# A top-64 attention kernel: the search for the 64th score works on exponentials, with a one-operand compare

## The chip, the cores and the metric

One core of a Trainium2 chip runs the whole program. The metric is the device time of one execution in microseconds, and where several are shown, their median. Engines are named as in the profile: PE multiplies matrices, DVE is the vector engine, ACT the scalar engine, POOL is GpSimd, SP issues transfers.

## What is computed

The program is a transformer of two layers on x of shape 32 x 256 x 128 in f32. The change touches the first attention alone:

```python
dots = jnp.einsum('bhid,bhjd->bhij', q, k) * SCALE
dots = jnp.einsum('bhij,hk->bkij', dots, pre_proj)
dots = jnp.where(causal[None, None], mask_value, dots)
kth = jax.lax.top_k(dots, TOPK)[0][..., -1:]
dots = jnp.where(dots < kth, mask_value, dots)
attn = jax.nn.softmax(dots, axis=-1)
attn = jnp.einsum('bhij,hk->bkij', attn, post_proj)
out = jnp.einsum('bhij,bhjd->bhid', attn, v)
```

There are 32 batches, 16 heads, 256 queries and 256 + 64 keys, the 64 being memory slots that every query sees. Of each row only the 64 largest scores are kept (TOPK = 64). After it come a layer norm, a channel mix, a second attention with 16 heads of 8 channels, and a layer of 8 experts, of which each token takes one.

## The kernel before

A batch takes 8 steps (STEPS), each for two heads of the first attention, so there are 256 steps. A step's scores S for two heads are 128 x 1024: for each head 192 columns for the first 128 queries and 320 for the second (COLS). There are four S buffers (AHEAD), one of exponentials E, one of marks work, two of probabilities Pr. The batches are pipelined: while one is in the first attention, the one before it is in the channel mix, the one before that in the second attention, and so on to the experts; the step functions of the five engines have this work written out by hand at fixed values of n. Nothing is planned at run time. Each engine works through its queue in order, and semaphores tie the queues together: wait_ge waits, and sem_inc, a queue instruction as well, takes back or gives.

The search for the 64th of step n runs through all engines.

- DVE, in the step n - 2: sum_sizes (L1043) adds the magnitudes of every second score. POOL then masks the diagonal (L507) and makes a first guess of a threshold from the sum (first_guess, L513).
- DVE, in the step n - 1: maxima (L1050). ACT, in the same step: count (L831) sums signs of S minus the guess. POOL's first_correction (L524 to L529) moves the guess, ACT counts again with the new one, and second_correction (L536, L538) gives the threshold. The aim is that the 64th is in the middle of the 16 values next under the threshold.
- DVE, in the step n: count_above (L970) compares S with the threshold, writes -2^118 where it is at or above it and 0 elsewhere, and adds these up; the instruction reads S and a broadcast column named taken. POOL's below (L484) adds S, which leaves the scores below the threshold. DVE's upper_eight (L980, L984) takes the eight largest of these out, lower_eight (L991) the next eight. rank_rows (L488 to L495) on POOL works out which of the 16 is the 64th, and by how much it is missed. PE adds the misses over the rows (L1593), and count_missed (L1024) and repair read the sum: if a row missed, all_eights (L1010, L1014) finds the 64th by eight rounds on DVE. choose_kth (L995 to L1000) picks it out.
- keep (L1063) compares S with the 64th, multiplies by E and adds up. E comes from exp_scores on ACT (L821), which needs E free (L818), given by POOL when keep is done. POOL's normalise (L554), in the step n + 1, divides; PE turns the probabilities (L1413), ACT copies them out (L712, PT), and PE multiplies them with the values (L1426).

The order within a step, as the queues have it, and around it:

- DVE: scores_copied, count_above for head 0, the maxima of the second attention (L958), sum_sizes, count_above for head 1, maxima, upper_eight for head 0, batch work, upper_eight for head 1, batch work, count_missed, lower_eight, repair, probs_wanted (waits for E and for Pr), choose_kth, keep, and flush, which waits for dve_did and sets it back to zero.
- POOL: probs_kept, spread_keys (L580, L583; in the steps 7 and 0 alone), below for head 0, first_correction, below for head 1, rank_rows, normalise, batch work, mask, second_correction, first_guess, batch work with the transfers of rows (L601, L625).
- ACT: scores_out (S), probs_out (PT), count with the guess, exp_scores, exp1 (L758) of the second attention, keys and values, batch work, probs1_out (E1T), count with the corrected guess.
- PE: project, batch work, turn_probs1 (L1448), scores, the sum of misses, scores1 (L1378), turn_probs, attend1 (L1461), attend.

## Time and profile before

| | |
|---|---|
| median of 3 runs | 4352.41 us (4341.83 to 4355.97) |
| the profiled execution's own time | 4354.92 us |
| its span, first to last instruction | 4353.1 us |
| mean granted clock of TensorE | 0.938 of full speed |
| instructions | 107127 |

The span is what the profile's views divide up; the time beside it is that of the same execution, 1.8 us more. Lines are those of the kernel before. A name such as PEq or DVEq is an engine's own queue, where semaphore instructions stand. In a timeline, a row is an instruction or a run of like ones, its two numbers are the start and the time from the first start to the last end, and brackets give the idle time before it and what ended it.

### The profile page before, as it was taken

How to read it: one execution, taken by the hardware profiler on the slowest of the kernel's cores; microseconds unless marked ns; L12 is line 12 of the kernel's file. 1: busy time of each engine (PE TensorE's matmuls, PEld its weight loads, DVE VectorE, ACT ScalarE, POOL GpSimd, SP SyncE). 2: the span in 40 equal slices, each digit the busy share in tenths (PEclk: the TensorE clock that was granted, in tenths of full speed). 3: DMA queues.
4: the chain of work that ended last, by engine and by line, in shares of the span. 5: the costliest groups of instructions: out<-in, count | busy, mean ns of one | idle time of the engine just before them, and what ended most of it. 6: DMA issues, size and time to landing. Idle time of an engine off the chain costs nothing. (4 is left out here: it accounts for less than half of the span.)

```text
span 4353.1 us, 107127 instructions
## 1 busy us (share of the span) xinstructions
PE 3920.2 (90%) x27214; PEld 3452.5 (79%) x27214; DVE 3683.4 (85%) x13316; ACT 3116.3 (72%) x8940; POOL 2466.5 (57%) x5854
## 2 busy tenths in 40 slices
PE   7778999999999999999799999999999999898866
PEld 5467888888888888888788888888888888787755
DVE  2499999999999999999999999999999999897223
ACT  0477878878887778778678877788878888775311
POOL 0266566666666666666566666666666666564122
PEclk9989999999999999999999999999999999998655
DMA  1000000000000000000000000000000000000013
GB/s 37 4 4 4 4 6 17 18 18 18 19 17 19 18 19 14 11 18 19 18 17 18 19 19 7 17 19 18 19 19 18 19 18 19 10 12 16 28 48 90
DMA packets 53780, 82.21 MB, mean 19 GB/s; under 512 B 9308, under 2 KB 40418, under 8 KB 52996
## 3 DMA queue, kind: packets, MB, share of 16 engines
q1 hardware_dynamic: 48132, 64.79, 5.1%
q0 software_dynamic: 4864, 9.00, 0.6%
q8 instruction: 243, 3.98, 0.4%
q14 instruction: 541, 4.43, 0.3%
HBM read 64.78 MB, written 10.10 MB: 17 GB/s over the span
## 5 line engine op out<-in xcount | busy, mean ns | idle before, releaser
L484 POOL TENSOR_TENSOR work<-work,S 128x512 f32<-128x512 f32 x512 | 652.9, 1275 | 734.9 <-POOLq L523 383.4
L1448 PE MATMUL bank<-ident,E 128*128 128x128 f32 x4096 | 551.1, 292 | 136.1 <-PEq L1360 136.1
L1448 PEld LDWEIGHTS bank<-ident,E 128*128 128x128 f32 x4096 | 518.1, 205 | 157.1 <-issue 154.3
L970 DVE SCALAR_TENSOR_TENSOR work<-S,threshold,taken 128x192 f32<-128x192 f32 (+1 forms) x1024 | 567.9, 591 | 79.7 <-DVEq L968 79.3
L1413 PEld LDWEIGHTS bank<-ident,Pr 128*128 128x128 f32 x4096 | 497.4, 196 | 161.1 <-issue 161.1
L1413 PE MATMUL bank<-ident,Pr 128*128 128x128 f32 x4096 | 558.5, 288 | 65.6 <-PEq L1360 63.1
L712 ACT ACTIVATE PT<-bank 128x512 f32<-128x512 f32 x512 | 305.7, 597 | 389.0 <-ACTq L786 389.0
L554 POOL TENSOR_SCALAR Pr<-Pr,rsumA 128x192 f32<-128x192 f32 (+1 forms) x1024 | 491.7, 495 | 78.6 <-POOLq L497 77.1
L712 ACT ACTIVATE E1T<-bank 128x512 f32<-128x512 f32 x512 | 305.4, 608 | 296.4 <-ACTq L811 293.7
L1387 PE MATMUL bank<-keys,xT 128*128 128x192 f32 (+1 forms) x2048 | 501.1, 389 | 16.0 <-PEq L1360 16.0
L831 ACT ACTIVATE signs<-S,neg_t 128x192 f32<-128x192 f32 (+1 forms) x1024 | 507.4, 508 | 5.7 <-ACTq L827 5.7
L1461 PEld LDWEIGHTS pv_bank<-vals,E1T 128*128 128x128 f32 x4096 | 498.3, 199 | 10.1 <-issue 6.5
L831 ACT ACTIVATE signs<-S,fit 128x192 f32<-128x192 f32 (+1 forms) x1024 | 504.5, 497 | 2.2 <-issue 1.7
L758 ACT ACTIVATE E<-bank,negmax 128x256 f32<-128x256 f32 x1024 | 397.3, 468 | 147.3 <-ACTq L755 145.3
L1461 PE MATMUL pv_bank<-vals,E1T 128*128 128x9 f32 x4096 | 498.8, 258 | 1.0 <-PEq L1454 1.0
L821 ACT ACTIVATE E<-S,neg_top 128x192 f32<-128x192 f32 (+1 forms) x1024 | 434.8, 496 | 69.8 <-ACTq L818 68.7
L1063 DVE SCALAR_TENSOR_TENSOR Pr<-S,kth,E 128x192 f32<-128x192 f32 (+1 forms) x1024 | 438.8, 484 | 9.0
L1426 PE MATMUL acc_bank<-vals,PT 128*128 128x128 f32 x3072 | 417.6, 290 | 0.1
L984 DVE MATCH_REPLACE8 work<-window,work 128x192 f32<-128x192 f32 (+1 forms) x1024 | 409.8, 407 | 0.0
L1387 PEld LDWEIGHTS bank<-keys,xT 128*128 128x128 f32 x2048 | 353.9, 197 | 65.1 <-issue 26.5
L980 DVE MAX8 window<-work 128x8 f32<-128x192 f32 (+1 forms) x1024 | 380.6, 412 | 22.4 <-DVEq L978 21.8
L1426 PEld LDWEIGHTS acc_bank<-vals,PT 128*128 128x128 f32 x3072 | 395.8, 206 | 0.4 <-issue 0.4
(223 smaller groups left out, 8136.2 us busy)
## 6 DMA issues: line engine op xcount, KB each, us to landing
wst<-experts_dram SPq DMA_DIRECT2D x70, 578.0 KB, 4.4
vals<-experts_dram SPq DMA_DIRECT2D x10, 578.0 KB, 4.3
xs<-sorted_dram SPq DMA_DIRECT2D x70, 65.0 KB, 2.8
xload<-L_attn_x_dram SPq DMA_DIRECT2D x32, 128.0 KB, 2.2
xres<-L_attn_x_dram SPq DMA_DIRECT2D x32, 128.0 KB, 2.2
out_dram<-yout,ids_i POOLq DMA_INDIRECT x80, 2.4
sorted_dram<-xrow,slot_i POOLq DMA_INDIRECT x64
keys<-sorted_dram SPq DMA_DIRECT2D x10, 65.0 KB, 2.6
```

The costliest lines, as they stand in the source:

```text
L484: pool.tensor_tensor(work[:, h, :], work[:, h, :], S[n % AHEAD][:, h, :], ALU.add).then_inc(below_ready, 1)
L554: last = pool.tensor_scalar(probs, probs, rsumA[m % 2][:, u:u + 1], 1.0, ALU.mult, ALU.mult)
L712: return act.activation(dst, src, ACT.Copy, **kw)
L821: last = act.activation(E[:, h, c0:c1], S[n % AHEAD][:, h, c0:c1], ACT.Exp, bias=negmax[n % AHEAD][:, h, t:t + 1])
L831: last = act.activation(signs[:, h, c0:c1], S[m % AHEAD][:, h, c0:c1], ACT.Sign, bias=neg_t[:, u:u + 1], accum_out=out[:, u:u + 1])
L970: last = dve.scalar_tensor_tensor(out=work[:, h, c0:c1], in0=S[n % AHEAD][:, h, c0:c1], scalar=threshold[:, u:u + 1], in1=taken[:, 0:1].br ...
L1063: dve.scalar_tensor_tensor(out=Pr[n % 2][:, PROBS[h][u % T]:PROBS[h][u % T] + c1 - c0], in0=S[n % AHEAD][:, h, c0:c1], scalar=kth[:, u:u + ...
L1387: last = pe.matmul(b[:, c0:c1], xT[:, t * P:(t + 1) * P], keys_flat[:, m, KEYS[h][t][0]:KEYS[h][t][1]], start=True, stop=True)
L1413: last = pe.matmul(b[:, j * P:(j + 1) * P], Pr[prev][:, c0:c0 + P], ident[:, :], start=True, stop=True)
L1426: last = pe.matmul(acc[:, t, :], PT[:, i, :], v, start=False, stop=last_of_batch and i in (5, 7), skip_group_check=True)
L1448: last = pe.matmul(b[:, (2 * jt + t) * P:(2 * jt + t + 1) * P], E1[:, t, h, jt * P:(jt + 1) * P], ident[:, :], start=True, stop=True)
L1461: last = pe.matmul(pv[:, t, h, :], E1T[i][:, jt, t, :], vals1[:, jt, h, :], start=(jt == 0), stop=(jt == T - 1))
```

## The change

The compare of S with the threshold becomes a tensor_scalar, which reads S alone. It writes 1 where a score is under the threshold and 0 elsewhere, and adds these up into under. POOL multiplies this with E instead of adding S, so that work holds the exponentials below the threshold. The windows, the choice, the repair and keep go over exponentials. rank is the count plus 63 less the width, from a constant seen_less. E has two buffers and is given head by head; ACT makes it ahead of the first count of signs. S is given back by POOL at its second multiplication. DVE no longer waits for E. The magnitudes are summed over the first 16 of each 64 scores (SAMPLE = 4), and the tables of the guess are made for that. DVE's own semaphore becomes two that take turns; the one of the step before is settled behind the second compare, and flush stays only at the end. The renaming of above to under and the new place of the weights' buffer E[0] are left out below.

```diff
-TAKEN = -2.0 ** 118
-SAMPLE = 2
+SAMPLE = 4
...
-        taken = sb("taken", P, 1)
+        seen_less = sb("seen_less", P, 2, T)
...
-        E = sb("E", P, 2, W0 + W1)
+        E = [sb(f"exps{i}", P, 2, W0 + W1) for i in range(2)]
...
-        dve_did = sem("dve_did")
+        dve_dids = [sem(f"dve_did{i}") for i in range(2)]
...
-                               (x1T[:, 0:1], 0.0), (vals1[:, :, :, :], 1.0), (taken[:, :], TAKEN)):
+                               (x1T[:, 0:1], 0.0), (vals1[:, :, :, :], 1.0),
+                               (seen_less[:, :, 0], TOPK - 1.0 - W0), (seen_less[:, :, 1], TOPK - 1.0 - W1)):
...
             def below(n, h):
 
-                pool.wait_ge(above_ready, 1)
-                pool.sem_inc(above_ready, -1)
-                pool.tensor_tensor(work[:, h, :], work[:, h, :], S[n % AHEAD][:, h, :], ALU.add).then_inc(below_ready, 1)
+                pool.wait_ge(E_ready, 1)
+                pool.sem_inc(E_ready, -1)
+                pool.wait_ge(under_ready, 1)
+                pool.sem_inc(under_ready, -1)
+                if h == 1:
+                    pool.sem_inc(S_free, 1)
+                pool.tensor_tensor(work[:, h, :], work[:, h, :], E[n % 2][:, h, :], ALU.mult).then_inc(below_ready, 1)
 
             def rank_rows():
 
-                pool.tensor_scalar(rank[:, :], above[:, :], 1 / TAKEN * -1.0, float(TOPK - 1), ALU.mult, ALU.add).then_inc(pool_did, seq.up())
+                pool.tensor_tensor(rank[:, :], under[:, :], seen_less[:, :, :].rearrange("p h t -> p (h t)"), ALU.add).then_inc(pool_did, seq.up())
...
                 pool.sem_inc(kept_ready, -1)
-                pool.sem_inc(S_free, 1)
                 pool.sem_inc(E_free, 1)
...
-            act.sem_inc(E_free, 1)
+            act.sem_inc(E_free, 2)
...
-                        last = act.activation(E[:, h, c0:c1], S[n % AHEAD][:, h, c0:c1], ACT.Exp, bias=negmax[n % AHEAD][:, h, t:t + 1])
-                last.then_inc(E_ready, 1)
+                        last = act.activation(E[n % 2][:, h, c0:c1], S[n % AHEAD][:, h, c0:c1], ACT.Exp, bias=negmax[n % AHEAD][:, h, t:t + 1])
+                    last.then_inc(E_ready, 1)
...
                     probs_out()
+                if "A" in on:
+                    exp_scores(n)
                 if live(it, n, 1):
                     count(n + 1, guessed, fit[(n + 1) % 2][:, 0, :], signsum[0])
-                if "A" in on:
-                    exp_scores(n)
...
-            def count_above(n, h):
+            def count_under(n, h):
...
                 for u, _, c0, c1 in units[2 * h:2 * h + 2]:
-                    last = dve.scalar_tensor_tensor(out=work[:, h, c0:c1], in0=S[n % AHEAD][:, h, c0:c1], scalar=threshold[:, u:u + 1],
-                                                    in1=taken[:, 0:1].broadcast_to([P, c1 - c0]), op0=ALU.is_ge, op1=ALU.mult,
-                                                    accum_out=above[:, u:u + 1])
-                last.then_inc(above_ready, 1)
+                    last = dve.tensor_scalar(work[:, h, c0:c1], S[n % AHEAD][:, h, c0:c1], threshold[:, u:u + 1], 0.0,
+                                             ALU.is_lt, ALU.add, accum_out=under[:, u:u + 1])
+                last.then_inc(under_ready, 1)
...
-                    src = S[n % AHEAD] if r <= 1 else work
+                    src = E[n % 2] if r <= 1 else work
...
-                    last = dve.tensor_reduce(sizes[m % 2][:, :, t], S[m % AHEAD][:, :, c0:c1:SAMPLE], AX.X, ALU.add, apply_absolute_value=True)
+                    last = dve.tensor_reduce(sizes[m % 2][:, :, t], S[m % AHEAD][:, :, c0:c1].rearrange("p h (g j) -> p h g j", j=MEM)[:, :, :, 0:MEM // SAMPLE], AX.XY, ALU.add,
+                                             apply_absolute_value=True)
...
             def probs_wanted():
 
-                dve.wait_ge(E_ready, 1)
-                dve.sem_inc(E_ready, -1)
                 dve.wait_ge(P_free, 1)
...
-                    dve.scalar_tensor_tensor(out=Pr[n % 2][:, PROBS[h][u % T]:PROBS[h][u % T] + c1 - c0], in0=S[n % AHEAD][:, h, c0:c1],
-                                             scalar=kth[:, u:u + 1], in1=E[:, h, c0:c1], op0=ALU.is_ge, op1=ALU.mult,
+                    dve.scalar_tensor_tensor(out=Pr[n % 2][:, PROBS[h][u % T]:PROBS[h][u % T] + c1 - c0], in0=E[n % 2][:, h, c0:c1],
+                                             scalar=kth[:, u:u + 1], in1=E[n % 2][:, h, c0:c1], op0=ALU.is_ge, op1=ALU.mult,
...
+            def settle(i):
+
+                if seqs[i].n:
+                    dve.wait_ge(dve_dids[i], seqs[i].n)
+                    dve.sem_inc(dve_dids[i], -seqs[i].reset())
...
             def step(it, n, on, turn):
+                nonlocal seq, dve_did
+                seq, dve_did = seqs[n % 2], dve_dids[n % 2]
...
                 if "A" in on:
-                    count_above(n, 1)
+                    count_under(n, 1)
+                settle((n + 1) % 2)
                 if live(it, n, 1):
                     maxima(n + 1)
...
                     keep(n)
-                flush()
```

## Rows read from the trace of the kernel before

**Rows 1.** The page, part 1: busy us, share of the span, instructions of each engine

```profile
PE 3920.2 (90%) x27214; PEld 3452.5 (79%) x27214; DVE 3683.4 (85%) x13316; ACT 3116.3 (72%) x8940; POOL 2466.5 (57%) x5854
```

**Rows 2.** Windows, one stretch of the middle: us, busy of PE, PEld, DVE, ACT, POOL

```profile
1000.00:2000.00 1000.00, 943.57 (x6894) 844.24 (x6893) 930.71 (x3385) 802.74 (x2305) 628.97 (x1495) 0.98 0.06 18
```

**Rows 3.** Waits of DVE: us in total, times, longest us

```profile
DVE work L970 <- DVEq L968: 79.3, 253, 4.0
...
DVE missed_n L1024 <- DVEq L1023: 38.4, 87, 4.1
```

**Rows 4.** Timeline of DVE around one step: start us, us, instruction, idle before

```profile
2021.33 0.18 DVE L1067 RECIPROCAL rsumA<-psumA 128x4 f32<-128x4 f32 x1
2021.76 0.42 DVE L970 SCALAR_TENSOR_TENSOR work<-S,threshold,taken 128x192 f32<-128x192 f32 x1 [0.26 <-DVEq L968]
...
2022.11 0.55 DVE L970 SCALAR_TENSOR_TENSOR work<-S,threshold,taken 128x320 f32<-128x320 f32 x1
...
2036.40 2.23 DVE L970 SCALAR_TENSOR_TENSOR work<-S,threshold,taken 128x320 f32<-128x320 f32 x1
```

**Rows 5.** Timeline of PE in the same step

```profile
2031.16 1.13 PE L1378 MATMUL bank<-keys,qT 32*128 32x256 f32 x8 [0.55 <-PEq L1360]
```

**Rows 6.** Lines L970 and L980: duration ns min/median/max, first and last start us

```profile
L970 DVE SCALAR_TENSOR_TENSOR work<-S,threshold,taken x1024: 398/541/2230, 180.7 to 3989.9; 128x192 f32<-128x192 f32 x171
...
L980 DVE MAX8 window<-work x1024: 339/417/495, 184.9 to 3993.4; 128x8 f32<-128x192 f32 x171
```

**Rows 7.** Groups of DVE, shapes apart: busy us, mean ns, idle before

```profile
L970 DVE SCALAR_TENSOR_TENSOR work<-S,threshold,taken 128x320 f32<-128x320 f32 x512 | 354.6, 693 | 0.0
...
L1063 DVE SCALAR_TENSOR_TENSOR Pr<-S,kth,E 128x320 f32<-128x320 f32 x512 | 281.2, 549 | 0.0
...
L970 DVE SCALAR_TENSOR_TENSOR work<-S,threshold,taken 128x192 f32<-128x192 f32 x512 | 250.4, 489 | 79.7 <-DVEq L968 79.3 <-DVEq L1038 0.3
...
L1063 DVE SCALAR_TENSOR_TENSOR Pr<-S,kth,E 128x192 f32<-128x192 f32 x512 | 214.2, 418 | 9.0
...
L1043 DVE TENSOR_REDUCE sizes<-S 128x2 f32<-128x320 f32 x256 | 121.4, 474 | 0.0
...
L1043 DVE TENSOR_REDUCE sizes<-S 128x2 f32<-128x192 f32 x256 | 87.4, 341 | 38.7 <-DVEq L1038 38.7
```

**Rows 8.** Timeline of POOL in the same step

```profile
2022.84 1.27 POOL L484 TENSOR_TENSOR work<-work,S 128x512 f32<-128x512 f32 x1 [3.64 <-POOLq L523]
2024.08 0.20 POOL L524 TENSOR_TENSOR moved<-fit,signsum 128x4 f32<-128x4 f32 x1
...
2025.50 1.28 POOL L484 TENSOR_TENSOR work<-work,S 128x512 f32<-128x512 f32 x1 [0.57 <-POOLq L483]
...
2036.39 1.89 POOL L583 TENSOR_TENSOR keys<-kT,routing 64x1024 f32<-64x1024 f32 x1
```

**Rows 9.** Lines L1086 and L1273: tensor_scalar of 128 elements, from SBUF and from PSUM

```profile
L1086 DVE TENSOR_SCALAR yout<-yacc,mv,rstd x80: 332/344/473, 785.8 to 4347.9; 128x128 f32<-128x128 f32 x80
...
L1273 DVE TENSOR_SCALAR x<-acc_bank,mv,rstd x64: 398/406/413, 298.7 to 4029.9; 128x128 f32<-128x128 f32 x64
```

**Rows 10.** Timeline of DVE, the one repair: its first search and the choice after it

```profile
2152.02 1.41 DVE L1014 MAX8 top<-S 128x8 f32<-128x192 f32 x4
...
2176.04 0.22 DVE L995 TENSOR_TENSOR chosen<-place,rank 128x64 f32<-128x64 f32 x1 [0.39 <-DVEq L1058]
```

**Rows 11.** Timeline of ACT in the step of rows 4

```profile
2020.12 0.60 ACT L712 ACTIVATE PT<-bank 128x512 f32<-128x512 f32 x1 [0.36 <-ACTq L786]
2020.61 0.45 ACT L831 ACTIVATE signs<-S,fit 128x192 f32<-128x192 f32 x1
...
2022.58 1.69 ACT L821 ACTIVATE E<-S,neg_top 128x192 f32<-128x192 f32 x4
2024.18 1.53 ACT L758 ACTIVATE E<-bank,negmax 128x256 f32<-128x256 f32 x4
...
2034.46 0.60 ACT L712 ACTIVATE PT<-bank 128x512 f32<-128x512 f32 x1 [0.36 <-ACTq L786]
```

19 lines of the change are left out of this document (11 added, 8 removed).

## The prediction

> **What bounds the kernel.** I read the page first for the load of the engines. PE is busy for 90% of the span and DVE for 85% [rows 1], but those are averages over a ramp, a tail and the long middle, so I took a window of the middle: 943.6 us of 1000 on PE, 930.7 on DVE, 802.7 on ACT, 629.0 on POOL [rows 2]. The two leaders are close, so the share does not decide. The waits do better. DVE's largest regular wait is the one ahead of the first count: 79.3 us in 253 turns, 0.31 us each [rows 3], and of that nearly all is there in every step, 0.26 us [rows 4], which looks like the handful of queue instructions that stand between the reciprocal and the count. The only wait of DVE for PE inside the step is 38.4 us in all [rows 3]. PE, by contrast, stands idle 0.55 us a step at one place where its own queue takes several semaphores [rows 5], and the rest of its idle time is waiting. So DVE is the engine that everything follows, and what leaves DVE's queue shortens the step, as long as nobody else is late.
>
> The length of a step: the count's 1024 instructions are 4 a step, so 256 steps, and they start between 180.7 and 3989.9 us [rows 6]. That is about 14.9 us a step (with some 4 us taken off for the last step's own counts), 14.83 without the one repair below. The head of about 180 us and the tail of about 350 us the change does not touch.
>
> **The compare.** Count and keep are the same kind of instruction (two inputs, one pointer scalar, an accumulator read behind it) on the same shapes. Keep takes 549 and 418 ns, the count 693 and 489 ns [rows 7]. The median over both forms is 541 ns, so most counts are normal, and the longest took 2.23 us [rows 6]. It began at 2036.40, 0.01 us after a POOL multiplication of 1.89 us, and ended 0.35 us after that had ended [rows 4, 8]. I read this as DVE's second input waiting for a POOL instruction. The excess is 512 x (693 - 549) + 512 x (489 - 418) ns = 74 + 36 = 110 us. The new compare has one input. The searches have one input too; they ran beside POOL's work 1024 times and none took over 495 ns [rows 6]. I take **-110 us**; the other end is 0.
>
> Does the compare itself get shorter? The nearest rows disagree. A tensor_scalar of 128 elements from SBUF has a median of 344 ns, from PSUM 406 [rows 9]. 62 ns less is about half of 128 elements at the 1.04 ns per element worked out below, so without an accumulator the SBUF form seems to run two elements at a time. With an accumulator every row runs at one element. I take keep's undisturbed price, 549 and 418 ns, for the compare: gain 0. The other end is half of 512 elements, twice a step: 0.53 us x 256 = 136 us more. The Trainium skill (SBUF — State Buffer, Who interferes with whom) excepts the tensor_scalar that also writes out its accumulator from the modes that use both ports; by it this gain is 0, without it 136 us.
>
> **The sizes.** 341 ns for 192 elements and 474 for 320 [rows 7]: 133/128 = 1.04 ns per element. Sampling a quarter takes 96 and 160 fewer, 0.100 + 0.166 us a step, **-68 us**. Runs of 16 instead of single elements can't be dearer than step 2, since the rows of step 2 already lie on the line; if runs were free of some cost, a little more is gained.
>
> **Two semaphores, one wait less.** Flush stood at the end of the step, in the 0.26 us gap [rows 4]. Now settle stands behind the second count, while DVE is computing. One of four queue instructions in the gap goes, and so does the wait for E_ready ahead of the choice. Bounds 0 and 0.2 us a step; I take 0.12, **-30 us**. E's second buffer takes ACT's wait for E_free away, which is off the path. S comes free earlier, at POOL's second multiplication; with four S buffers nobody waited for it.
>
> Gross: -110 - 68 - 30 = **-208 us**, 0.81 us a step.
>
> **More repairs.** Where the 64th is outside the window of 16, DVE does all eight rounds. The trace shows this once: from 2152.02 to the choice at 2176.04, 24.0 us [rows 10]. A coarser sample gives a noisier guess. How often it misses follows from the inputs, not from time: I put the formulas of the guess, both corrections and the count through the reference's scores. With the old sample one step of 256 misses, as in the trace; with runs of 16 in 64, four do. Three more are 3 x 24 = **+72 us**. The bounds are 0 and, as single rows near the edge can tip by rounding, 2 more than that, 120.
>
> **The multiplication and what is moved ahead of it.** POOL multiplies where it added, 1.27 us [rows 8]. I expect the same; only the operation changes. But it now reads E. ACT's four exponentials (1.69 us) go in front of the first count of signs (2020.61 to 2022.58, 1.97 us) [rows 11]. In that step, PT's second copy ends at 2020.72; the exponentials would then be done at 2022.3 (first head 2021.6) and POOL's first multiplication started at 2022.84 [rows 8]: hidden. The signs would be ready at 2024.3 instead of 2022.6. Behind that wait on POOL stand the three small operations of the correction and the second multiplication, in that order; behind that, DVE's second search. The small ones took from 2024.08 to 2024.93 (2025.50 less the 0.57 us idle before it) [rows 8], so with hand-overs the second multiplication could start at 2025.4. It started at 2025.50, held by the second count. So the cover is just used up, and in steps where ACT is later, or DVE now 0.3 to 0.8 us earlier, it shows. In the steps where POOL first has its 1.9 us multiplication [rows 8], the first product isn't ready before, however fast DVE's count was. I put the give-back at 1.1 us a batch of 8 steps (0.7 in the step with that POOL work, 0.2 in two of the short ones): **+35 us**; bounds 0 and 100.
>
> **Sum.** 4354.9 us (span 4353.1 and 1.8 around it) - 208 + 72 + 35 = 4253.9. The median of the runs, 4352.4, is 2.5 below the profiled execution: **4251**.
>
> **The rivals.**
> *PE takes over.* At 94.4% of the middle PE has 0.84 us a step left, and 0.55 is its own queue's [rows 2, 5]. If only 0.3 us can be had: -77 + 72, 4347, no change. For it: the step above has PE without any other gap. Against it: in other steps it does wait, and matmul times overlap in the record. Chance 0.10.
>
> *ACT's order closes a loop that is slower than DVE (the slower side).* Place: signs of n+1, correction, second multiplication, normalise, PE's turning, PT copies, exponentials, signs. From the end of the multiplication at 2026.78 to the end of the PT copy at 2035.06 (2034.46 + 0.60) are 8.3 us; exponentials and signs 3.7, correction 1.0, multiplication 1.3 [rows 8, 11]: 14.3 us. That is near the 14.2 a step that I forecast, but it decides only where it lies above it. With POOL's 1.9 us in front of it in two steps of eight it would be 14.7, against 14.83 now without the repair: -28 + 72, so 4396. For it: ACT idles for PT and would be late at once. Against it: 8.3 us contains waiting that can shrink, since PE and ACT follow DVE. It decides from a PT copy later than 0.4 us before the step's start. Chance 0.13.
>
> *The compare runs two elements at a time.* 136 us less on DVE, but PE is busy for 94.4% of 14.9, 14.1 us, and lets at most 0.1 us of it through: 4225. The Trainium skill says in that section that such a mode makes the instruction wait for GpSimd and GpSimd for it; then the 110 us stay and 136 come, which gives 4225 as well. Chance 0.05.
>
> *The repairs stay at one*, because the chip's rounding or my reading of the order is off: 4251 - 72 = 4179. Chance 0.06.
>
> *The change doesn't free the compare*: POOL's instructions hold one-input instructions too. Then -98 + 72 + 35, 4361, within 0.3%. Against it: the searches' longest, 495 ns [rows 6]. Chance 0.04.
>
> **How the numbers follow.** The forecast has 0.62. A measurement of this kernel tells about 0.3%, 13 us, from no change. Faster: 0.62, 0.05 and 0.06, and half of PE's 0.10, 0.78. Same: the other half and the freed compare's 0.04, 0.09. Slower 0.13. The range takes the forecast's own bounds (repairs two more, 4299; give-back 100, 4316; queue terms and give-back at their best, 4196), the rival of the repairs and PE's: 4175 to 4355. It leaves out the slower rival's 4396 and a tail below the rival of the repairs.
>
> **What would show it.** Compare rows at about 549 and 418 ns with no maximum above 0.7 us; sizes at about 241 and 308 ns; 4 repairs, so 128 searches in L1014's place; a gap ahead of the first count near 0.15 us; DVE's waits for the second product some tens of us in all; the step at about 14.2. I am wrong if compare rows keep outliers, if DVE's wait for the product or for PE's missed count grows past 0.3 us a step, or if the number of repairs is another.

## The result, and the profile after

| | before | after |
|---|---|---|
| median of 4 runs | 4350.95 us | 4395.3 us |
| lowest to highest | 4341.83 to 4355.97 | 4389.6 to 4397.84 |
| span of the profiled execution | 4353.1 us | 4396.1 us |
| mean granted clock of TensorE | 0.938 | 0.924 |

The changed kernel is **slower by 1.0%**: the ratio is 1.0099, 95% interval 1.0085 to 1.0113. The forecast was 4251, with a range up to 4355, so the miss is 144 us. The rival on the slower side gave 4396; how much of its mechanism was there is told further down.

Page of the kernel after, part 1 (answers to [rows 1]), and windows (answer to [rows 2]; columns: us, busy of PE, PEld, DVE, ACT, POOL, granted clock, share of DMA, GB/s):

```profile
PE 3942.1 (90%) x27214; PEld 3480.5 (79%) x27214; DVE 3598.0 (82%) x13586; ACT 3106.9 (71%) x8940; POOL 2465.6 (56%) x5855
```

```profile
200.00:4000.00 3800.00, 3490.40 (x25076) 3121.64 (x25077) 3409.50 (x12965) 2953.08 (x8518) 2349.14 (x5615) 0.95 0.05 16
...
1000.00:2000.00 1000.00, 954.36 (x6945) 856.08 (x6945) 904.83 (x3434) 805.27 (x2321) 640.17 (x1518) 0.97 0.06 17
```

DVE did lose work, 3683.4 to 3598.0 us, although it now does four repairs instead of one. The time went up all the same, and PE's went up with it, 3920.2 to 3942.1, for the same 27214 matmuls. The same window of the kernel before, 200 to 4000 us:

```profile
200.00:4000.00 3800.00, 3502.39 (x25337) 3124.93 (x25338) 3530.57 (x12839) 2988.64 (x8594) 2376.80 (x5666) 0.97 0.05 16
```

The mean clock in it fell from 0.97 to 0.95. Added up from the trace, the time at the lower of TensorE's two levels grew from 248 to 365 us within these 3800. Not all of this is in ordinary steps: some 114 of the 365 us lie in the four steps with a repair and the steps right behind them, against some 20 of the 248 before.

Groups of DVE, shapes apart (answer to [rows 7]; columns: busy us, mean ns, idle before and what ended it):

```profile
L1065 DVE SCALAR_TENSOR_TENSOR Pr<-exps,kth 128x320 f32<-128x320 f32 x512 | 281.1, 549 | 0.0
L974 DVE TENSOR_SCALAR_CACHE_REDUCE work<-S,threshold 128x320 f32<-128x320 f32 x512 | 277.7, 542 | 0.0
...
L974 DVE TENSOR_SCALAR_CACHE_REDUCE work<-S,threshold 128x192 f32<-128x192 f32 x512 | 208.9, 408 | 51.4 <-DVEq L972 51.4
...
L983 DVE MAX8 window<-work 128x8 f32<-128x192 f32 x512 | 182.3, 356 | 113.5 <-DVEq L981 112.9
...
L1046 DVE TENSOR_REDUCE sizes<-S 128x2 f32<-128x160 f32 x256 | 79.3, 310 | 0.0
...
L1046 DVE TENSOR_REDUCE sizes<-S 128x2 f32<-128x96 f32 x256 | 62.2, 243 | 39.4 <-DVEq L1041 39.4
```

Lines L974 and L1017 (answer to [rows 6] and to the first of [rows 10]; duration ns min/median/max, first and last start):

```profile
L974 DVE TENSOR_SCALAR_CACHE_REDUCE work<-S,threshold x1024: 399/476/549, 182.5 to 4032.9; 128x192 f32<-128x192 f32 x171
```

```profile
L1017 DVE MAX8 top<-work x112: 341/418/479, 289.8 to 3926.5; 128x8 f32<-128x192 f32 x56, 128x8 f32<-128x320 f32 x56
L1017 DVE MAX8 top<-exps x16: 342/418/479, 286.7 to 3904.5; 128x8 f32<-128x192 f32 x8, 128x8 f32<-128x320 f32 x8
```

On DVE's own account the forecast is met: the compare takes 542 and 408 ns, where the count took 693 and 489, and none takes over 549 ns, where the longest took 2230. That is 512 x 151 + 512 x 81 ns = 119 us. In the trace of the kernel before, 100 of the 1024 counts take over 0.1 us more than keep's price, 114 us in all, and each of them runs beside a POOL instruction with two inputs: 42 beside a multiplication of 1.9 us (68 us), 58 beside the addition of S (46 us). The sizes take 310 and 243 ns instead of 474 and 341: 256 x 262 ns = 67 us. The searches of the repair number 112 + 16 = 128, so four repairs.

The waits of DVE and PE (answer to [rows 3]; us in total, times, longest):

```profile
DVE window L983 <- DVEq L981: 112.9, 170, 2.6
DVE yacc L1075 <- DVEq L1073: 110.6, 36, 18.4
DVE negmax L962 <- DVEq L961: 66.4, 14, 8.6
DVE missed_n L1027 <- DVEq L1026: 59.0, 114, 6.2
DVE work L974 <- DVEq L972: 51.4, 254, 4.3
```

```profile
PE bank L1605 <- PEq L1372: 56.8, 43, 2.2
```

In the kernel before, the rows of the wait for the product and of PE's for the misses were:

```profile
DVE window L980 <- DVEq L978: 21.8, 70, 1.3
...
PE bank L1593 <- PEq L1360: 15.0, 14, 4.1
```

The gap ahead of the first compare shrank, 79.3 to 51.4 us (0.31 to 0.20 a step). DVE's wait for POOL's product grew from 21.8 to 112.9 us, its wait for the misses from 38.4 to 59.0, and PE's own wait for the misses, which POOL makes behind the second product, from 15.0 to 56.8. The product itself, now a multiplication, takes what the addition took, 1.28 us [rows 8].

### The profile page after: what moved, and what is told of

Same layout as the page of the kernel before. It is cut to its first block and busy times, and to the rows that moved or that the text cites. A ratio compares the mean times of both kernels' runs of the same rounds, so it can differ in the third digit from the quotient of the medians.

```text
span 4396.1 us, 107657 instructions
## 1 busy us (share of the span) xinstructions
PE 3942.1 (90%) x27214; PEld 3480.5 (79%) x27214; DVE 3598.0 (82%) x13586; ACT 3106.9 (71%) x8940; POOL 2465.6 (56%) x5855
## 5 line engine op out<-in xcount | busy, mean ns | idle before, releaser
L488 POOL TENSOR_TENSOR work<-work,exps 128x512 f32<-128x512 f32 x512 | 652.4, 1274 | 720.4 <-POOLq L485 598.3
L1425 PEld LDWEIGHTS bank<-ident,Pr 128*128 128x128 f32 x4096 | 510.5, 202 | 150.6 <-issue 150.6
L1460 PE MATMUL bank<-ident,E 128*128 128x128 f32 x4096 | 537.0, 287 | 60.4 <-PEq L1372 60.2
L1460 PEld LDWEIGHTS bank<-ident,E 128*128 128x128 f32 x4096 | 506.7, 201 | 78.1 <-issue 75.1
L557 POOL TENSOR_SCALAR Pr<-Pr,rsumA 128x192 f32<-128x192 f32 (+1 forms) x1024 | 502.6, 507 | 78.1 <-POOLq L501 77.8
L1473 PEld LDWEIGHTS pv_bank<-vals,E1T 128*128 128x128 f32 x4096 | 510.7, 203 | 10.9 <-issue 7.3
L1473 PE MATMUL pv_bank<-vals,E1T 128*128 128x9 f32 x4096 | 510.2, 261 | 1.5 <-PEq L1466 1.0
L1399 PE MATMUL bank<-keys,xT 128*128 128x192 f32 (+1 forms) x2048 | 491.2, 383 | 14.2 <-PEq L1372 14.2
L974 DVE TENSOR_SCALAR_CACHE_REDUCE work<-S,threshold 128x192 f32<-128x192 f32 (+1 forms) x1024 | 448.3, 475 | 51.5 <-DVEq L972 51.4
L983 DVE MAX8 window<-work 128x8 f32<-128x192 f32 (+1 forms) x1024 | 383.6, 416 | 113.5 <-DVEq L981 112.9
L1065 DVE SCALAR_TENSOR_TENSOR Pr<-exps,kth 128x192 f32<-128x192 f32 (+1 forms) x1024 | 438.3, 484 | 9.0
L824 ACT ACTIVATE exps<-S,neg_top 128x192 f32<-128x192 f32 (+1 forms) x1024 | 433.6, 497 | 1.8 <-issue 1.8
```

The costliest lines, as they stand in the source:

```text
L488: pool.tensor_tensor(work[:, h, :], work[:, h, :], E[n % 2][:, h, :], ALU.mult).then_inc(below_ready, 1)
L557: last = pool.tensor_scalar(probs, probs, rsumA[m % 2][:, u:u + 1], 1.0, ALU.mult, ALU.mult)
L824: last = act.activation(E[n % 2][:, h, c0:c1], S[n % AHEAD][:, h, c0:c1], ACT.Exp, bias=negmax[n % AHEAD][:, h, t:t + 1])
L974: last = dve.tensor_scalar(work[:, h, c0:c1], S[n % AHEAD][:, h, c0:c1], threshold[:, u:u + 1], 0.0, ALU.is_lt, ALU.add, accum_out=under[: ...
L1065: dve.scalar_tensor_tensor(out=Pr[n % 2][:, PROBS[h][u % T]:PROBS[h][u % T] + c1 - c0], in0=E[n % 2][:, h, c0:c1], scalar=kth[:, u:u + 1], ...
L1399: last = pe.matmul(b[:, c0:c1], xT[:, t * P:(t + 1) * P], keys_flat[:, m, KEYS[h][t][0]:KEYS[h][t][1]], start=True, stop=True)
```

## One step of the trace: from POOL to the clock

The length of a step is the distance between the first compares of two steps. Its mean over the batches 3 to 29, without steps that hold a repair, in us:

| step n | 0 | 1 | 2 | 3 | 4 | 5 | 6 | 7 | mean |
|---|---|---|---|---|---|---|---|---|---|
| before | 15.77 | 15.73 | 13.97 | 13.82 | 14.96 | 13.81 | 14.30 | 17.50 | 14.98 |
| after | 13.88 | 16.16 | 13.54 | 13.80 | 14.40 | 13.97 | 15.24 | 17.49 | 14.81 |

Step 0, where POOL's multiplication of 1.9 us stood beside the count, lost 1.9 us; step 6 got 0.9 us longer, and step 5 lost nothing, although DVE has (119 + 67) / 256 = 0.73 us less to do in a mean step. The mean step got shorter by 0.17 us, 44 us in 256 steps, but three more repairs of 24.5 us (experiment 1) cost 73, and the first three batches, which the table leaves out, took some 12 us more than their repair accounts for. The question is why only 0.17 of 0.73 us came through. The transition from 5 to 6 is the place to look. Timeline of POOL there (start us, us; in brackets idle before and its end); step 5 begins at 1571.26, step 6 at 1585.32:

```profile
1569.23 2.30 POOL L573 TENSOR_SCALAR x<-x2pre,mv,rstd 128x128 f32<-128x128 f32 x2 [0.30 <-POOLq L521]
1572.62 1.12 POOL L604 DMA_INDIRECT out_dram<-yout,ids_i  x1 [1.09 <-POOLq L602]
1574.05 0.98 POOL L604 DMA_INDIRECT out_dram<-yout,ids_i  x1 [0.30 <-POOLq L527]
1575.03 1.31 POOL L488 TENSOR_TENSOR work<-work,exps 128x512 f32<-128x512 f32 x1
...
1577.59 1.28 POOL L488 TENSOR_TENSOR work<-work,exps 128x512 f32<-128x512 f32 x1 [0.45 <-POOLq L485]
...
1579.78 0.20 POOL L499 TENSOR_TENSOR missed<-outside 128x4 f32<-128x4 f32 x1
```

DVE in the same stretch:

```profile
1571.60 0.54 DVE L974 TENSOR_SCALAR_CACHE_REDUCE work<-S,threshold 128x320 f32<-128x320 f32 x1
...
1576.48 0.75 DVE L983 MAX8 window<-work 128x8 f32<-128x192 f32 x2 [0.76 <-DVEq L981]
```

PE in the same stretch (the first line is from the step before it), and three windows:

```profile
1568.36 1.85 PE L1473 MATMUL pv_bank<-vals,E1T 128*128 128x9 f32 x16
...
1580.50 0.19 PE L1605 MATMUL bank<-missed,ones 128*1 128x4 f32 x2 [1.26 <-PEq L1372]
1581.41 1.13 PE L1390 MATMUL bank<-keys,qT 32*128 32x256 f32 x8 [0.71 <-PEq L1372]
1582.47 3.08 PE L1425 MATMUL bank<-ident,Pr 128*128 128x128 f32 x16
1585.34 3.42 PE L1473 MATMUL pv_bank<-vals,E1T 128*128 128x9 f32 x16
```

```profile
1576.00:1582.00 6.00, 4.02 (x30) 3.31 (x30) 5.29 (x22) 4.71 (x15) 4.63 (x13) 1.00 0.00 1
1582.00:1594.00 12.00, 12.00 (x62) 11.53 (x59) 8.88 (x33) 6.20 (x19) 6.01 (x17) 0.57 0.00 1
1594.00:1605.00 11.00, 11.00 (x81) 9.70 (x80) 8.02 (x32) 7.57 (x20) 5.12 (x14) 1.00 0.01 5
```

Read it in this order. DVE's compare for head 0 ends at 1572.14 (1571.60 + 0.54). POOL is still at the row transfers that write_rows put at the end of step 4, and starts the product at 1575.03. DVE, early, waits 0.76 us for it. The product for head 1 starts at 1577.59, the misses are there at 1579.98, and PE stands idle 1.26 us for them and 0.71 behind them (0.55 in [rows 5]). Right after that the granted clock is 0.57 in the mean of 12 us, most of them at the lower of the two levels (0.5 of full speed, 1.2 GHz), with PE busy for all 12; then it is 1.00 again. The same 16 matmuls (L1473) that took 1.85 us a step earlier take 3.42. So a faster DVE met a POOL that was no faster, and PE paid for the wait a second time, at its clock.

This batch is one of the worst. Step 5 takes about 14.1 us in nearly all of the batches 3 to 29, but in nine of them its end is at the lower level, and behind these step 6 takes 16.0 us (six times) or 19.2 to 19.3 (three times, this one among them). In 17 of the others step 6 has no time at the lower level and takes 13.8 to 14.5 us, as in the kernel before, where it takes 14.2 to 14.6 and never has any. The 0.9 us by which the mean of step 6 grew are in those nine batches. Why the clock falls in these and not in their neighbours, whose step 5 is as long, no run here shows.

## The experiments

Each is timed beside the kernel before on the same chip; ratios are to that. The experiments 1 to 4, 5 to 8, 9 to 12, 13 to 16 and 17 to 18 were on a chip each, and the median of the kernel before was 4351.1 to 4358.8 us on them. With the spread of each run's own executions, a difference of under some 10 us between two experiments says little.

### 1. The changed kernel without its repairs

```diff
-                with dve.If(n_missed > 0):
+                with dve.If(n_missed > 1000000000):
```

> The changed kernel with the repair branch never taken. It leaves out the eight rounds of search in the four steps whose window misses the 64th, so a few rows keep another number of scores. Repairs theory: 4 repairs of 24 us go, 4395 - 96 = 4299, so that without repairs the change is a gain of about 28 us on a kernel before that would stand at 4327. If PE's clock after each repair matters as well, some 5 us less for each, 4280. If the loss lay elsewhere in the step and repairs were hidden, under 40 us go.

Measured: 4297.27, ratio 0.9851 (0.9819 to 0.9883). Four repairs cost 98 us, 24.5 each, against 24.0 in [rows 10]; the interval leaves each some 4 us either way. That term stood.

### 2. The second product ahead of the first correction

```diff
                 if "A" in on:
                     below(n, 0)
+                    below(n, 1)
                 if live(it, n, 1):
                     first_correction(n + 1)
                 if "A" in on:
-                    below(n, 1)
                     rank_rows()
```

> The changed kernel with POOL's second multiplication ahead of the first correction. Held-product theory: the product no longer waits for ACT's first signs; DVE's wait ahead of the searches falls from 113 us to about 30, and the time falls by 40 to 90 us, to about 4330. PE-and-ACT-loop theory: the product is early, but DVE then waits at the count of misses and at probs instead, and the time moves by less than 15 us. Slower if the correction, now behind the multiplication, makes ACT's second count late: it begins some 7 us into the step and the correction would be done at 6, so I do not expect that.

Measured: 4386.3, ratio 1.0066 (1.0042 to 1.0091), 9 us less than the changed kernel. The waits of DVE in it:

```profile
DVE missed_n L1027 <- DVEq L1026: 66.4, 106, 5.0
...
DVE window L983 <- DVEq L981: 60.6, 123, 3.7
```

The wait for the product halved, 112.9 to 60.6, and the time hardly followed: the 9 us are about as large as the spread. The theory that the correction's wait for ACT, in front of the second product, holds the step has fallen as the main cause: what DVE doesn't wait there it waits at the misses (59.0 to 66.4) and elsewhere, and step 6 got longer still, 15.24 to 16.08 us, because the clock fell ahead of it in more batches (table under the clock, below).

### 3. ACT's exponentials back behind the first count of signs

```diff
-                if "A" in on:
-                    exp_scores(n)
                 if live(it, n, 1):
                     count(n + 1, guessed, fit[(n + 1) % 2][:, 0, :], signsum[0])
+                if "A" in on:
+                    exp_scores(n)
```

> The changed kernel with ACT's first count of signs ahead of the exponentials again, as before the change. Held-product theory: signs come 1.7 us earlier, exponentials 2 us later; the first product starts at 1.5 to 3 us into the step instead of 1.1, the second is free of the signs. Both products then wait for the exponentials, so the time gets no better, 4395 to 4440. If the order alone did the harm, the time falls to about 4330.

Measured: 4458.65, ratio 1.0238 (1.0204 to 1.0271), 63 us above the changed kernel. POOL's largest wait:

```profile
POOL work L488 <- POOLq L527: 766.1, 228, 26.8
```

L527 belongs to the correction, which stands behind the first product in POOL's queue, so it can't be what that product waits for. The times show what is: in the step at 2022.50 us the signs end at 2023.25, ACT starts the exponentials at 2023.15, and the product starts at 2024.32, when head 0's can just be done, after 4.54 us idle. DVE's wait for the product rose to 167.4 us. Given a product that reads exponentials, the order of the change is the better of the two. Exponentials on the way to the product are dear in either.

### 4. The old sample in the changed kernel

```diff
-SAMPLE = 4
+SAMPLE = 2
...
-  S[m % AHEAD][:, :, c0:c1].rearrange("p h (g j) -> p h g j", j=MEM)[:, :, :, 0:MEM // SAMPLE], AX.XY
+  S[m % AHEAD][:, :, c0:c1:SAMPLE], AX.X
```

> The changed kernel with the sizes of the kernel before: every second score, its tables too. The window misses in one step instead of four: 72 us less. The two sums of magnitudes are 0.27 us a step longer, 68 us more if DVE sets the step everywhere, but if DVE waits for PE, ACT or the products in most steps then only a part of that, about 20. So 4395 - 72 + 68 = 4391 where DVE is the bound, and about 4343 where it is not.

Measured: 4309.56, ratio 0.9895 (0.9858 to 0.9933), 86 us less. Three repairs of 24.5 are 73 of them. If the coarser sample had brought its 68 us, taking it back would have gained 5; it gained 86. So the sizes' 68 did not come at all. Another 13 seem to have gone, but the interval of this run alone is 16 us either way.

### 5. The compare alone, on the kernel before

The product then multiplies scores: work holds the scores below the threshold and zeros, so a row whose 64th score is negative may choose another score. The instructions are the same for every row.

```diff
-  dve.scalar_tensor_tensor(out=work[...], in0=S[...], scalar=threshold[...], in1=taken[...], op0=ALU.is_ge, op1=ALU.mult, accum_out=above[...])
+  dve.tensor_scalar(work[...], S[...], threshold[...], 0.0, ALU.is_lt, ALU.add, accum_out=above[...])
...
-  pool.tensor_tensor(work[:, h, :], work[:, h, :], S[n % AHEAD][:, h, :], ALU.add)
+  pool.tensor_tensor(work[:, h, :], work[:, h, :], S[n % AHEAD][:, h, :], ALU.mult)
...
-  pool.tensor_scalar(rank[:, :], above[:, :], 1 / TAKEN * -1.0, float(TOPK - 1), ALU.mult, ALU.add)
+  pool.tensor_tensor(rank[:, :], above[:, :], seen_less[...], ALU.add)
```

> The kernel before with the one-input compare and nothing else: POOL multiplies the marks with the scores, not with exponentials, so scores at or above the threshold become 0, and rows whose 64th score is negative choose another one; the work done is the same. If the 110 us by which the old compare waited for POOL are a real loss, the time falls by that, to about 4245. If POOL was late in those steps anyway, DVE waits for the product instead, and about half or less goes, 4290 to 4340. Rows of the compare at 542 and 408 ns in both cases.

Measured: 4249.77, ratio 0.9759 (0.9738 to 0.978), 103 us less than before. Its groups:

```profile
L971 DVE TENSOR_SCALAR_CACHE_REDUCE work<-S,threshold 128x320 f32<-128x320 f32 x512 | 277.6, 542 | 0.0
L971 DVE TENSOR_SCALAR_CACHE_REDUCE work<-S,threshold 128x192 f32<-128x192 f32 x512 | 208.8, 408 | 84.0 <-DVEq L969 83.8
```

The first term, -110, is nearly all there when it stands alone. It came where POOL's 1.9 us multiplication stands beside the count (step 0, 15.77 to 14.11 us), in step 5 (13.81 to 13.11) and in step 7 (17.50 to 17.01); no other step lost over 0.2. This one part of the change brings more than twice what the whole of it loses.

### 6. The two semaphores alone

```diff
-        dve_did = sem("dve_did")
+        dve_dids = [sem(f"dve_did{i}") for i in range(2)]
...
                     count_above(n, 1)
+                settle((n + 1) % 2)
...
                     keep(n)
-                flush()
```

> The kernel before with two semaphores in turn and the settling behind the second count, nothing else. It takes one queue instruction out of the gap ahead of the first count, 0.1 us a step: 25 us less if DVE sets the step, under 10 if PE and ACT do.

Measured: 4314.97, ratio 0.9918 (0.9901 to 0.9934), 38 us less, 0.15 a step. The gap ahead of the first count fell from 79.3 to 51.2 us.

### 7. The sizes alone

The edit of experiment 4 the other way round, on the kernel before.

> The kernel before with the sizes from runs of 16 and their tables, nothing else. Four steps miss instead of one: 3 x 25 = 75 us more. DVE's queue is 68 us shorter. If DVE sets the step in the kernel before, the two nearly cancel, about 4360. If PE and ACT set it in most steps, only 10 to 30 us of the 68 come through, 4400 to 4415.

Measured: 4422.08, ratio 1.0168 (1.0151 to 1.0185), 69 us more. Three repairs are 73; DVE's 67 us less of work brought 4.

### 8. The old sample and the second product first, together

Experiments 2 and 4 in one kernel.

> The changed kernel with the old sizes and POOL's second multiplication ahead of the first correction. 4310 from the old sizes, and about 9 more from the order as in the other pair if the two are independent: 4300. If the order was held back by the repairs only, 4270.

Measured: 4363.82, ratio 1.0023 (1.0006 to 1.0039): 54 us above experiment 4 instead of some 10 below. In step 6, which takes 16.7 us in the mean here, DVE waits for the second attention's queries and keys and for x (56.5 us at the rope's line, 46.6 at x's). The trace has the 54 us: steps 5 and 6 together take 1.9 us more than in experiment 4, some 62 us in 32 batches, and the clock fell in one of them in 21 of 24 batches instead of 5 (table under the clock, below). Why this order makes it fall so often, and in experiment 2 only in 14 of 23, no run shows. An order that costs nothing in one neighbourhood costs 54 us in another.

### 9. Compare and semaphores together

Experiments 5 and 6 in one kernel; what 5 says of rows with a negative 64th holds here and in 10.

> The kernel before with the one-input compare over scores (POOL multiplies by the scores, so rows whose 64th score is negative choose another one) and the two semaphores. If the two gains add, 4353 - 103 - 38 = 4212. If either used up what the other could give, because PE and ACT now set the step, 4235 to 4250.

Measured: 4242.26, ratio 0.9748 (0.9725 to 0.9771): 109 us less than its before, where the parts alone gave 103 + 38 = 141. Behind the compare, the semaphores are worth 7 by the medians and 5 by the ratios, whose intervals nearly coincide, so perhaps nothing. Yet the gap ahead of the first count fell here as it did alone, by 28 us (83.8 in experiment 5, 55.5 here).

### 10. Exponentials ahead of the count, product still from scores

Experiment 9 with two E buffers and the changed kernel's order on ACT; the product still reads S.

```diff
+                if "A" in on:
+                    exp_scores(n)
                 if live(it, n, 1):
                     count(n + 1, guessed, fit[(n + 1) % 2][:, 0, :], signsum[0])
-                if "A" in on:
-                    exp_scores(n)
```

> The same kernel with two buffers of exponentials and ACT's exponentials ahead of the first signs, but with products still made from scores, so that POOL does not wait for exponentials. If the order of ACT is what costs (signs 1.7 us later, behind them the correction and the second product), the time rises from about 4212 by 50 to 100, near the 4310 of the changed kernel with old sizes. If the wait of the products for exponentials is what costs, it stays within 20 of 4212.

Measured: 4272.12, ratio 0.982 (0.9802 to 0.9838). The order alone costs 30 us. From here to experiment 4 are another 37 (33 by the ratios). There the product reads E; with that S comes free earlier and DVE no longer waits for E, and I take neither to cost time. So the exponentials on the path cost 67, with some 20 us either way.

### 11 and 12. Exponentials made one step earlier

On the changed kernel, ACT makes the exponentials of the next step at the end of its step, behind the second count; the first count opens the step again. Experiment 12 has the old sample as well.

```diff
-                if "A" in on:
-                    exp_scores(n)
                 if live(it, n, 1):
                     count(n + 1, guessed, fit[(n + 1) % 2][:, 0, :], signsum[0])
...
                 if live(it, n, 1):
                     count(n + 1, neg_t_ready, neg_t, signsum[1])
+                    exp_scores(n + 1)
```

> The changed kernel with ACT's exponentials of step n+1 made at the end of step n, behind its second count, where ACT waits for PE's turned probabilities in most steps; the first signs are ahead as before the change. If exponentials on the path from the copied probabilities to the products are the price, about 100 us of it goes: 4290 to 4310. If PE or DVE set the step by themselves, the time stays near 4395.

> The same with the old sizes, so with one repair: 85 less than the run before it, as in the other pair, 4205 to 4225. It would then be faster than both kernels of the study and do the whole computation.

Measured: 4321.72, ratio 0.9919 (0.9897 to 0.9941), 74 less than the changed kernel; and 4259.36, ratio 0.979 (0.9771 to 0.9808), 50 less than experiment 4 and 62 less than experiment 11, where 85 was expected. Taking the exponentials off the path gives most of the 67 back. With this, the search over exponentials is faster than the kernel before.

### 13 and 14. Before without repairs, with the old and with the new sample

Both leave out the rounds of the repair, as experiment 1 does.

> The kernel before with its one repair left out (one row keeps another number of scores). 24 us go: 4327. This is the partner of the next run.

> The kernel before with the new sizes and its repairs left out (four rows keep another number of scores). Against the partner: if the 0.27 us a step taken from DVE come through, 4327 - 68 = 4259; if something else sets the step at that place, 4315 to 4330; if the shift even lets PE wait more and its clock fall, above 4330.

Measured: 4328.59, ratio 0.9931 (0.9911 to 0.9952), and 4325.51, ratio 0.9932 (0.991 to 0.9953). This is the cleanest reading of the sizes: 67 us off DVE, 3 us off the time, and the intervals all but coincide. Waits of DVE in 13, then in 14:

```profile
DVE missed_n L1024 <- DVEq L1023: 40.5, 92, 4.4
```

```profile
DVE missed_n L1024 <- DVEq L1023: 60.4, 117, 4.5
...
DVE window L980 <- DVEq L978: 43.5, 96, 3.6
```

The mean steps show where it went: step 6 got shorter by 0.34 us (14.31 to 13.96) and step 4 by 0.37 (15.01 to 14.64), but step 5 longer by 0.80 (13.82 to 14.62); the other five changed by 0.12 at most. By DVE's work alone each should have lost 0.26. The longer step 5 goes with the clock: in a mean step 5 TensorE is at the lower level for 0.71 us in 13 and for 3.03 in 14, and in no other step does this time change by more than 0.13.

### 15. DVE lighter by another amount

On the kernel before, the maxima of the second attention go over half of its keys, some 136 us less on DVE. The softmax then subtracts the maximum of half the keys.

```diff
-  psum(f"s1_{h}")[:, :].rearrange("p (t j) -> p t j", t=T),
+  psum(f"s1_{h}")[:, :].rearrange("p (t j) -> p t j", t=T)[:, :, 0:TOK // 2],
```

> The kernel before with the two maxima of the second attention's scores taken over the first half of the keys (the softmax comes out the same up to rounding). It takes 2 x 0.27 us a step from DVE, next to the sizes in the queue, 136 us in all, and lets ACT's second-attention exponentials start earlier. If DVE sets the step, 4215 to 4260; if PE and ACT set it at this place, 4320 or more.

Measured: 4327.62, ratio 0.9931 (0.9911 to 0.9952): about 30 us for 136. DVE is not the engine that everything follows. Here too step 5 got longer, 13.81 to 14.97 us, with 3.16 us of it at the lower clock.

### 16. PE lighter

On the kernel before, the second attention multiplies only the first half of its probabilities with the values; the other half of these products is left out.

> The kernel before with half of the second attention's products with the values left out (8 of 16 matrix instructions a step, so its output is another): 0.85 us a step less on PE. If DVE sets the step, within 15 us of 4352, or slower where PE waits more and its clock falls; if PE sets it in most steps, 100 us or more go.

Measured: 4345.12, ratio 0.9975 (0.9959 to 0.9991), so 11 to 14 us. PE doesn't set the step alone either: its wait ahead of L1448 grew from 136.1 to 336.4 us. My reading of 15 and 16 is that the step is a ring of hand-overs, and what is taken from one member is waited out unless the next one in turn is ready.

### 17. The rows written one step later

Experiment 14, with POOL's two row transfers at the end of step 5 instead of step 4.

```diff
-                if n == 4 and "D" in on:
+                if n == 5 and "D" in on:
                     write_rows()
```

> The kernel before with the new sizes, its repairs left out, and POOL's transfer of finished rows (two indirect transfers of about 1.1 us) at the end of step 5 instead of step 4. Sink theory: in step 4 POOL's queue (the correction, the normalising of x2, the transfers) ends after DVE has begun step 5, so what DVE saves is waited out there; with the transfers in the next step 20 to 40 us of the sizes' 68 come through, 4285 to 4305 against 4326. If PE and ACT alone are the sink, or the transfers only delay step 6 instead, it stays within 12 of 4326.

Measured: 4264.91, ratio 0.9807 (0.9784 to 0.983), 61 us less than experiment 14 (54 by the ratios, as they ran on two chips). Step 5 falls from 14.62 to 12.89 us, which is 1.73 x 32 = 55 of the 61, and DVE's wait for the misses goes back:

```profile
DVE missed_n L1024 <- DVEq L1023: 40.6, 86, 1.9
```

In step 5 POOL's first product starts in the mean 1.08 us after DVE's first compare, against 2.58 in 14 and 2.15 in 13, and the time at the lower clock is 0.13 us instead of 3.03. So with the row transfers at the end of step 4, POOL's lateness and the clock behind it swallow what DVE saves in step 5. The same move was not run with the old sample, and step 5 is now below the 13.82 of experiment 13, so how much of the 61 is the sizes' and how much the move would have given anyway stays open.

### 18. The best version

Experiment 12 with the rows written in step 5. Nothing of the computation is left out.

> The kernel with exponentials a step earlier and the old sizes, and POOL's transfer of finished rows at the end of step 5 as in the run before. By the sink theory 15 to 35 us less than 4259; otherwise within 12 of it, or slower where step 6 gets the delay.

Measured: 4235.38 (4230.4 to 4242.03), ratio 0.973 (0.9708 to 0.9752). It beats both kernels, the one before by 2.7% and the changed one by 160 us. From experiment 12 the move gives 24, as expected, but not where the theory has it: step 5 stays as it was (12.91 and 12.98 us), and steps 7 and 0 get shorter, 17.43 to 17.03 and 13.96 to 13.75. So the number came out by another path than the one expected.

## Why the prediction was wrong, point by point

The runs make a ladder from before to after, each rung one part on top of the last. Medians in us:

| | median | step | forecast |
|---|---|---|---|
| before | 4351.1 | | |
| one-input compare (5) | 4249.8 | -101 | -110 |
| and two semaphores (9) | 4242.3 | -7 | -30 |
| and exponentials first on ACT (10) | 4272.1 | +30 | |
| and the product from exponentials (4) | 4309.6 | +37 | +35 with the row above |
| and runs of 16: the changed kernel | 4395.3 | +86 | -68 + 72 = +4 |

(5 and 4 were run beside medians of before of 4353 and 4354, 2 to 3 us higher; the last two steps carry 15 to 20 us either way.) The misses, 9 + 23 + 32 + 82, are the 144 us, but for 2 between the medians of before and rounding.

**The compare** was right in mechanism and nearly in size. The slow counts all ran beside a two-input instruction of POOL; with one input the outliers are gone, and 101 to 103 of 110 us came. That the compare itself gains nothing held too: 542 and 408 ns, 7 and 10 under keep's [rows 7]. The rival that it would run two elements at a time fell, and so did the ones that it would not be freed, that the repairs would stay at one, and that PE takes over: it allowed a gain of 77 us, and experiment 9 has 109 with all of PE's work in place. That rival took PE's idle of 0.55 us in [rows 5] for one of every step; in the whole trace it is there in 100 of 256:

```profile
PE bank L1378 <- PEq L1360: 70.7, 100, 1.5
```

The Trainium skill (SBUF — State Buffer, Who interferes with whom) excepts the tensor_scalar that also writes out its accumulator from the modes that use both ports. This trace agrees: 542 and 408 ns are no faster than keep's two-input form, and none was held beyond 549.

**The semaphores** were right alone, 38 for a forecast of 30, but worth 7 behind the compare. It is not that the two come off one wait: the gap ahead of the first count lost the same 28 us with and without the new compare. What failed is that the time follows a shorter gap; behind the compare it is waited out elsewhere, and where I can't say.

**The repairs** were right: four, at 24.5 us, +73 for a forecast of +72.

**The sizes are the step that failed.** The instructions shortened as forecast, 67 for 68 us. I then let all of it through to the time, because I had read DVE as the engine that everything follows. Experiments 13 and 14 put 3 us in its place, 7 puts 4, and inside the changed kernel it is a loss of 13, which the spread covers. DVE does not set the pace by itself. The two rows that should have warned me stood ahead of the prediction: in [rows 2] PE is busier than DVE, and in [rows 3] DVE already waits for the misses in 87 steps. Nor was that DVE's only wait for PE inside a step, as I had written: its maxima of the second attention wait for PE too, 61.2 us in 15 times. I had taken a small wait as a bound on what DVE can lose. It is only the wait that there is at the present pace; each us taken from DVE turns into that wait as soon as its partner, here POOL behind the row transfers, is not early enough. The step table of experiments 13, 14 and 17 shows this for step 5; for the other seven it is a reading. The prediction never asked of each of the 8 steps who is late next; it did this for one step and gave the rest a flat amount.

**The give-back** had the right place and half the size: exponentials ahead of the signs and of the product, +67 for +35, within the bound of 100. I had costed it from one step in which the cover was just used up, and put 0.2 us into two of the other seven.

**The clock** was no term at all. What it does shows where steps 5 and 6 are sorted by whether TensorE was at its lower level in either (batches 5 to 29, without those with a repair in the steps 4 to 6; means of the two steps together, us):

| | batches with lower level | steps 5 + 6, with it | without |
|---|---|---|---|
| before | 2 of 24 | 29.1 | 28.1 |
| 13, no repairs | 6 of 25 | 28.8 | 28.0 |
| 14, no repairs, runs of 16 | 24 of 25 | 28.8 | 28.1 (one batch) |
| 17, and rows later | 1 of 25 | 28.5 | 26.8 |
| 10, exponentials first on ACT | 4 of 24 | 27.5 | 27.3 |
| 4, and product from exponentials | 5 of 24 | 32.7 | 27.7 |
| 8, and second product first | 21 of 24 | 31.1 | 28.1 |
| the changed kernel | 9 of 23 | 31.2 | 28.5 |
| 2, second product first | 14 of 23 | 31.6 | 28.1 |
| 11, exponentials a step earlier | 0 of 23 | | 27.0 |

In the changed kernel the two steps are 1.36 us longer in the mean than before. As an estimate from this table, 9/23 x (31.2 - 28.5) less 2/24 x (29.1 - 28.1), about 1.0 us of that, 31 us in 32 batches, is the clock; the rest is waiting. The same sum puts most of the 37 us between 10 and 4 down to it. But waits come first: in 13 and 14 the two steps are as long without the lower level, so DVE's saving is gone before the clock comes in, and 17 gains 1.2 us there at full clock. No run changes the clock alone.

**The slower rival** gave 4396 and the run 4395. Its two terms hold as well: -28 without repairs, where experiments 1 and 13 give 4297 - 4329 = -31, and +72. That the number is so close is partly luck, as it was added up with 8.3 us that, in its own words, contain waiting. Its mechanism, a loop through ACT's order that sets the step, is only partly borne out: the exponentials on the path cost 67 us (experiments 10 and 4), and off it 74 come back (11). But experiment 12 gains 62 over 11 by undoing the sizes, where three repairs are 73; so with that loop opened the sizes still bring only some 11 of 68, give or take 13. What eats them is not ACT's order alone. The rival deserved more than 0.13.

Of the signs that I had named, three came (compare rows, sizes rows, 128 searches) and a fourth in part (a gap of 0.20 us for 0.15). The step is 14.8 us and not 14.2. One that I had said would make me wrong came: DVE's wait for the product grew to 112.9 us, 0.44 a step where I had put the limit at 0.3. Its wait for the misses, 59.0 us or 0.23 a step, stayed under it.

## What to carry to other kernels

An engine at 93% in the middle of a pipeline is not a bound: before crediting work taken off it, go through each stage of the period and ask which partner is ready early enough to let the gain through; here 67 us off DVE gave 3, 136 gave 30, and moving two transfers of POOL gave 54 to 61 in one kernel and 24 in another. Gains that were measured alone don't add, so run or reason them as a ladder and not as a list. Where a short wait can cost TensorE its clock, look at single batches and not at means: here a step of 14.4 us became one of 16.0 or 19.3. When a hand-over is given a new input, price the input's place in its producer's queue in every stage; making the exponentials a step earlier turned a loss of 1% into a gain.

## What the runs showed of the hardware

- The tensor_scalar with an accumulator appears in the trace as TENSOR_SCALAR_CACHE_REDUCE and takes 542 ns for 320 elements and 408 for 192, so (542 - 408) / 128 = 1.05 ns per element, and a read of the accumulator of 83 ns stands behind it as behind keep. With POOL's 512 products and 64 multiplications of 1.9 us in the same kernel its longest was 549 ns. The two-input form in its place had 100 of 1024 over 0.1 us too long, each beside a two-input instruction of POOL, the longest 2230 ns.
- TensorE's granted clock was 0.57 over 12 us right after PE had idled 1.26 and 0.71 us, in the middle of a kernel that keeps it busy for 90% of the span; 16 matmuls that took 1.85 us at full clock took 3.42. Step 6 then lasted 19.3 us instead of 14.4. The mean granted clock of the kernel fell from 0.938 to 0.924.
- The same exchange of two POOL instructions gave 9 us in one kernel (experiment 2) and cost 54 in another (8). In both it made the clock fall in more batches, 14 of 23 for 9 and 21 of 24 for 5; why, no run shows.
